# Third image in the order of the second, taps of the row pairs copied by two engines, mean of x added in the copy of x1

## What was changed

Three parts.

1. The blocks of the row pairs are copied by two engines: ScalarE copies the first two (256 columns) behind `gn1_std(1, 0, 1)` and ahead of the first map, VectorE the third (128 columns) in the old place, after waiting for ScalarE's. The first convolution waits for both.
2. The third image (b = 2) gets the order of the second: `second_image` becomes `early_image(b, par)` and is called for images 1 and 2 (`EARLY` is `range(1, 3)`); on ScalarE the left differences of image 2 move ahead of its positive parts.
3. `copy_natural` adds the mean of x as a bias operand, with the function Identity in place of the copy. The shift of the output then lacks the mean of x: it becomes att times `rstd_offset`, which is (vals1 - mv1) * vals0 on four columns and is computed by VectorE ahead of its wait for the last vector. At the end there are three small operations instead of four; the shift no longer depends on `ar`.

```diff
@@ScalarE
             gn1_std(1, 0, 1)
+            act.wait_ge(wtrans, 1)
+            nc.scalar.copy(wt[:, 0:2, :].rearrange("p a n -> p (a n)"), ps[:, 5, 0:2 * P]).then_inc(pairs_ok, 1)
             act.wait_ge(gn1_ok, 1)
             fill_gmap(0)
...
-                if b == 1:
-                    left_differences(1, 1)
+                if b in EARLY:
+                    left_differences(b, b % 2)
                 positive_parts(b, b % 2)
...
-                    if b > 1:
+                    if b not in EARLY:
                         left_differences(b, b % 2)
                     far_mask(b - 1)
...
-                nc.scalar.copy(x1[:, j], ps[:, NAT_BANK[j % 3], 0:Q]).then_inc(nat_ok, 1)
+                nc.scalar.activation(x1[:, j], ps[:, NAT_BANK[j % 3], 0:Q], ACT.Identity,
+                                     bias=mv1[:, j // 2, 0:1]).then_inc(nat_ok, 1)
@@TensorE
-                    pe.wait_ge(pairs_ok, 1)
+                    pe.wait_ge(pairs_ok, 2)
@@VectorE
             dve.wait_ge(wtrans, 1)
-            v.tensor_copy(wt[:, 0:3, :].rearrange("p a n -> p (a n)"), ps[:, 5, 0:3 * P]).then_inc(pairs_ok, 1)
+            dve.wait_ge(pairs_ok, 1)
+            v.tensor_copy(wt[:, 2, :], ps[:, 5, 2 * P:3 * P]).then_inc(pairs_ok, 1)
...
+            def early_image(b, par):
+                h, g = hrow[:, par], hrow[:, 1 - par]
+                dve.wait_ge(along, 4 * b)
+                v.tensor_tensor(vd[:], g[:, 0], g[:, 1], ALU.subtract).then_inc(across, 1)
+                dve.wait_ge(across, 2 * b - 1)
+                v.tensor_tensor(vd[:], vd[:], ab[:, 1 - par, 0], ALU.mult).then_inc(across, 1)
+                dve.wait_ge(across, 2 * b)
+                v.tensor_tensor(xd[:, b - 1], vd[:], g[:, 1], ALU.add).then_inc(image_done, 1)
+                dve.wait_ge(left_ok, b + 1)
+                dve.wait_ge(pos_ok, b + 1)
+                v.copy_predicated(rows3(h), ...).then_inc(along, 1)
+                differences(b + 1, 1 - par)
...
-            second_image()
-            for b in range(2, B - 1):
-                image_step(b, b % 2)
+            for b in range(1, B - 1):
+                if b in EARLY:
+                    early_image(b, b % 2)
+                else:
+                    image_step(b, b % 2)
...
+            v.tensor_tensor(rstd_offset[:], vals[:, 1], mv1[:, :, 0], ALU.subtract).then_inc(rstd_offset_ok, 1)
+            dve.wait_ge(rstd_offset_ok, 1)
+            v.tensor_tensor(rstd_offset[:], rstd_offset[:], vals[:, 0], ALU.mult).then_inc(rstd_offset_ok, 1)
             dve.wait_ge(vec_ps, 1)
...
-            link(v.tensor_tensor(ar[:], att[:], vals[:, 0], ALU.mult))
-            then(v.tensor_tensor(c1[:], ar[:], vals[:, 1], ALU.mult))
-            v.tensor_scalar(s1[:], ar[:], 1.0, None, ALU.add)
+            dve.wait_ge(rstd_offset_ok, 2)
+            then(v.tensor_tensor(ar[:], att[:], vals[:, 0], ALU.mult))
+            then(v.tensor_tensor(c1[:], att[:], rstd_offset[:], ALU.mult))
             wait()
-            v.tensor_tensor(c1[:], c1[:], mv1[:, :, 0], ALU.add).then_inc(out_scale_ok, 1)
+            v.tensor_scalar(s1[:], ar[:], 1.0, None, ALU.add).then_inc(out_scale_ok, 1)
```

More of the change, by code:

```diff
@@ L45, in deform_conv_then_covariance_attention @@
     STATS = 6
+    EARLY = range(1, 3)
     x_pair = x.rearrange("(t par) c h w -> (par c) t (h w)", par=2)
@@ L109, in deform_conv_then_covariance_attention @@
         count = sb("far_count", [P, 1])
+        rstd_offset = sb("rstd_times_offset", [P, T])
         most = sb("far_images_and_places_beyond_two", [1, 1])
@@ L290, in deform_conv_then_covariance_attention @@
         att_ps = sem("attention_in_psum")
+        rstd_offset_ok = sem("rstd_times_offset_ready")
         out_scale_ok = sem("out_scale_ready")
@@ L1002, in image_step @@
                     largest_offset()
-            def second_image():
-                h, g = hrow[:, 1], hrow[:, 0]
-                dve.wait_ge(along, 4)
+            def early_image(b, par):
+                h, g = hrow[:, par], hrow[:, 1 - par]
+                dve.wait_ge(along, 4 * b)
                 v.tensor_tensor(vd[:], g[:, 0], g[:, 1], ALU.subtract).then_inc(across, 1)
-                dve.wait_ge(across, 1)
-                v.tensor_tensor(vd[:], vd[:], ab[:, 0, 0], ALU.mult).then_inc(across, 1)
-                dve.wait_ge(across, 2)
-                v.tensor_tensor(xd[:, 0], vd[:], g[:, 1], ALU.add).then_inc(image_done, 1)
-                dve.wait_ge(left_ok, 2)
-                dve.wait_ge(pos_ok, 2)
-                v.copy_predicated(rows3(h), windows(rows(pos[:, 1, 1, :]), 3, 0).bitcast(i32),
-                                  windows(dx[:, 1, 0:HH, 1:1 + W], 3, MC - 1)).then_inc(along, 1)
-                differences(2, 0)
-                dve.wait_ge(along, 5)
-                v.copy_predicated(h[:, 0], pos[:, 1, 0, :].bitcast(i32), h[:, 2]).then_inc(chosen, 1)
-                dve.wait_ge(above_ok, 2)
-                v.copy_predicated(rows(mrow[:, 1]), rows(pos[:, 1, 0, :]).bitcast(i32),
-                                  hmap[:, 1, 2:2 + HH, 1:1 + W]).then_inc(chosen, 1)
-                dve.wait_ge(chosen, 3)
-                dve.wait_ge(off_ok, 2)
-                v.tensor_tensor(h[:, 0:2], h[:, 0:2], windows(off[:, 1, :, 1], 2, 0), ALU.mult).then_inc(along, 1)
-                dve.wait_ge(abs_ok, 2)
-                v.tensor_tensor(far[:, 1], ab[:, 1, 0], ab[:, 1, 1], ALU.max).then_inc(far_ok, 1)
-                dve.wait_ge(along, 6)
-                v.tensor_tensor(rows(h[:, 1]), rows(h[:, 1]), hmap[:, 1, 1:1 + HH, 1:1 + W],
@@ new lines, in early_image @@
+                dve.wait_ge(across, 2 * b - 1)
[4 more added lines that the diff above has]
+                dve.wait_ge(pos_ok, b + 1)
+                v.copy_predicated(rows3(h), windows(rows(pos[:, par, 1, :]), 3, 0).bitcast(i32),
+                                  windows(dx[:, par, 0:HH, 1:1 + W], 3, MC - 1)).then_inc(along, 1)
@@ new lines, in early_image @@
+                differences(b + 1, 1 - par)
+                dve.wait_ge(along, 4 * b + 1)
+                v.copy_predicated(h[:, 0], pos[:, par, 0, :].bitcast(i32), h[:, 2]).then_inc(chosen, 1)
+                dve.wait_ge(above_ok, b + 1)
+                v.copy_predicated(rows(mrow[:, par]), rows(pos[:, par, 0, :]).bitcast(i32),
+                                  hmap[:, b, 2:2 + HH, 1:1 + W]).then_inc(chosen, 1)
+                dve.wait_ge(chosen, 2 * b + 1)
+                dve.wait_ge(off_ok, b + 1)
@@ L1030, in second_image @@
+                v.tensor_tensor(h[:, 0:2], h[:, 0:2], windows(off[:, b, :, 1], 2, 0), ALU.mult).then_inc(along, 1)
+                dve.wait_ge(abs_ok, b + 1)
+                v.tensor_tensor(far[:, b], ab[:, par, 0], ab[:, par, 1], ALU.max).then_inc(far_ok, 1)
+                dve.wait_ge(along, 4 * b + 2)
+                v.tensor_tensor(rows(h[:, 1]), rows(h[:, 1]), hmap[:, b, 1:1 + HH, 1:1 + W],
                                 ALU.add).then_inc(along, 1)
-                dve.wait_ge(chosen, 4)
@@ L1032, in second_image @@
-                v.tensor_tensor(h[:, 0], h[:, 0], mrow[:, 1], ALU.add).then_inc(along, 1)
+                dve.wait_ge(chosen, 2 * b + 2)
+                v.tensor_tensor(h[:, 0], h[:, 0], mrow[:, par], ALU.add).then_inc(along, 1)
             def zero_far(g, b0, b1):
```

## What the kernel has to compute

```python
x = x + deform(group_norm(x))        # 32 groups of 2 channels
x = x + attention(group_norm(x))
```

## The kernel as it stood

| | us |
|---|---|
| median of 3 runs | 100.12 (99.66 to 100.27) |
| the profiled execution | 100.33 |
| its span in the trace | 98.1 |
| busy: TensorE | 83.1 (85%) |
| busy: VectorE | 77.7 (79%) |
| busy: ScalarE | 63.9 (65%) |
| busy: GpSimd | 17.3 (18%) |

### Profiler output for the unedited kernel

The page is one execution under the profiler, slowest core; times in us unless marked ns, Lnnn a source line. Parts: engine busy times, 40 slices in busy tenths (PEclk is TensorE's granted clock), DMA queues, the critical chain, the costliest instruction groups (busy, mean ns, idle before and its releaser), DMA issues.

```text
span 98.1 us, 2359 instructions
## 1 busy us (share of the span) xinstructions
PE 83.1 (85%) x873; PEld 58.4 (60%) x873; DVE 77.7 (79%) x262; ACT 63.9 (65%) x141; POOL 17.3 (18%) x41
## 2 busy tenths in 40 slices
PE   5995999999999999999980399999899999898200
PEld 4873655455545554555650289999788888786200
DVE  6659859998699999999999999889945548764420
ACT  2328369995999899877889789249222237784440
POOL 7964997000000000000000482000000000000000
PEclk9999999999999999999998557999999999999555
DMA  2584741989969695693030005000000000000066
GB/s 39 201 260 145 171 136 36 199 262 233 231 176 198 184 189 179 145 246 120 0 120 3 0 0 170 0 0 0 0 7 0 0 3 7 0 0 7 0 246 235
DMA packets 5483, 10.18 MB, mean 104 GB/s; under 512 B 1216, under 2 KB 2272, under 8 KB 5472
## 3 DMA queue, kind: packets, MB, share of 16 engines
q1 hardware_dynamic: 4784, 9.29, 34.6%
q0 software_dynamic: 528, 0.45, 1.8%
q10 hardware_dynamic: 160, 0.30, 1.0%
HBM read 1.92 MB, written 5.14 MB: 72 GB/s over the span
## 4 chain that ended last, share of the span: by engine, by line
PE 41%; DVE 35%; ACT 9%; issue 6%; DMA 4%; ACTq 1%; DVEq 0%
PE ps L702 15%; PE ps L736 7%; DVE rows_at_x L976 6%; PE ps L839 5%; PE ps L780 4%; DMA x_pairs<-in_x_dram 4%; ACT relu_out L610 3%; DVE rows_at_x L991 3%; PE ps L746 3%; DVE rows_at_x L985 3%; DVE row_difference L971 3%; DVE rows_at_x L997 2%; DVE largest_abs_offset L965 2%; DVE neighbour_row L987 2%; DVE rows_at_x L1000 2%
## 5 line engine op out<-in xcount | busy, mean ns | idle before, releaser
L702 PE MATMUL ps<-gmap,w_off_taps 128*64 128x288 f32 (+1 forms) x384 | 38.3, 414 | 1.1 <-DVE w_off_taps L945 1.1
L702 PEld LDWEIGHTS ps<-gmap,w_off_taps 128*64 128x64 f32 (+1 forms) x384 | 19.7, 133 | 18.8 <-issue 6.1
L495 ACT COPY rows_at_x<-x_differences 128x864 f32<-128x864 f32 x8 | 7.3, 916 | 3.2 <-DVE x_differences L953 2.1
L442 POOL DMA_INDIRECT slot_offset<-offset_scratch,gather_rows x1 | 2.1, 2068 | 38.4 <-DVE gather_rows L1056 38.4
L976 DVE COPY_PREDICATED rows_at_x<-positive_offsets,x_differences 128x864 f32<-128x864 int32 x7 | 8.3, 1184 | 0.4 <-ACT positive_offsets L506 0.4
L506 ACT ACTIVATE positive_offsets<-ps 128x576 f32<-128x576 f32 x8 | 5.2, 650 | 4.0 <-PE ps L702 4.0
L488 ACT ACTIVATE gmap<-x_pairs,gn_shift,gn_rstd 64x576 f32<-64x576 f32 x8 | 7.0, 879 | 0.5 <-DVE gn_shift L935 0.4
L736 PEld LDWEIGHTS ps<-ident,x_pairs 128*96 128x96 f32 x48 | 6.7, 198 | 0.4 <-issue 0.4
L736 PE MATMUL ps<-ident,x_pairs 128*96 128x128 f32 x48 | 6.9, 316 | 0.0
L520 ACT ACTIVATE abs_offsets<-offsets 128x576 f32<-128x576 f32 x8 | 6.6, 826 | 0.2
L746 PE MATMUL ps<-w_pw_blocks,relu_out 128*96 128x128 f32 x48 | 6.3, 281 | 0.0
(11 more groups left out here) (209 smaller groups left out, 169.2 us busy)
## 6 DMA issues: line engine op xcount, KB each, us to landing
offset_scratch<-offsets SPq DMA_DIRECT2D x8, 288.0 KB, 3.3
hmap<-gmap SPq DMA_DIRECT2D x16, 98.0 KB, 2.5
gmap_scratch<-gmap SPq DMA_DIRECT2D x8, 196.0 KB, 3.2
gmap<-gmap SPq DMA_DIRECT2D x7, 189.0 KB, 2.8
x_pairs<-in_x_dram SPq DMA_DIRECT2D x4, 288.0 KB, 3.4
out_dram<-result SPq DMA_DIRECT2D x4, 288.0 KB, 2.6
w_off_natural<-in_L_conv_w_off_dram ACTq DMA_DIRECT2D x2, 144.0 KB, 3.8
w_natural<-in_L_conv_w_dram POOLq DMA_DIRECT2D x4, 2.0 KB, 2.4
```

The costliest lines, as they stand in the source:

```text
L495: nc.scalar.copy(rows3(hrow[:, par]), windows(dx[:, par, 0:HH, 0:W], 3, MC - 1)).then_inc(left_ok, 1)
L702: return mm(ps[out, 2 * par + chunk, 0:Q], wt[rows, slot, out], conv_window(gmap[rows, b], at, NP), start=start, stop=stop)
```

## Forecast, written ahead of the run

TensorE's start was taken to bound everything up to the third image's offsets, VectorE's resumption everything after. -0.27 - 0.27 + 0.21 - 0.12 = -0.45 us from 100.12 gave 99.67 us; range 99.5 to 100.3, wider 99.0 to 100.5.

## On the chip

New time over old: 0.9939, so faster.

The changed kernel takes 99.39 us in the median of 20 runs (99.09 to 101.22), the kernel before 100.25 us (99.3 to 101.38, 20 runs). The ratio of the two is 0.9939, 95% interval 0.9912 to 0.9966: 0.6 us faster. The profiled execution took 99.38 us, span 97.2, against 100.33 and 98.1.

The account below looks back on a forecast made before the run.

Parts of the forecast that it names:

- the cover: ScalarE's idle 0.42 us ahead of the first map, said to be almost exactly as long as the 0.38 us tap copy.
- The new wait: VectorE, ahead of L965 of the fourth image: a wait of about 0.6 us for ScalarE's absolute offsets.
- +0.21: Eight natural copies with a bias operand, 0.106 us each: 0.05 each for fifth and sixth, 0.11 for the eighth.
- -0.12: The end, from attention product to result: 0.47 us instead of 0.59, as the shift no longer needs the product.
- the two figures that I weighed: Cost of a bias operand on a ScalarE copy: 0.106 us by a pair of rows, about 93 ns by the Trainium skill.
- rival A: L736 block: clock returns earlier against the work, block ends up to 0.59 us sooner, 99.1 us; chance 0.14.
- rival B: L736 block: clock returns later against the work, costing 0.42 us per microsecond, up to +1.7, 101.3 us; chance 0.07.
- a span that moves with the clock in L736: One of three signs named beforehand that would show the forecast wrong, at the block of 48 TensorE records; no size given.

Follow-up runs that it names:

- e10: Changed kernel with one idle product instead of five at TensorE's start: 101.55 us (6 runs), ratio 1.0119 to the kernel before.
- e11: Changed kernel with the fourth image in the early order and 13 idle products in TensorE's pause: 99.37 us, ratio 0.9901 to the kernel before.
- e8: Changed kernel with all three row-pair blocks copied by ScalarE, none by VectorE: 99.55 us, ratio 0.9962 to the kernel before.
- e6: Changed kernel with the fourth image in the early order as well: 99.61 us, ratio 0.996 to the kernel before.
- e2: Kernel before with only the third image's new order (part 2): 99.61 us, ratio 0.9959 to the kernel before.
- e9: Kernel before with one idle product instead of five at TensorE's start: 100.97 us, ratio 1.0029 to the kernel before.
- e5: Changed kernel with 13 idle products in TensorE's pause: 99.28 us, ratio 0.9935 to the kernel before.
- e4: Kernel before with 13 idle products in TensorE's pause: 100.04 us, ratio 0.9991 to the kernel before without them.
- e12: As e11, with all three row-pair blocks copied by ScalarE: 99.30 us, ratio 0.9919 to the kernel before.
- e1: Kernel before with only the row-pair taps copied by two engines (part 1): 99.83 us, ratio 0.9968 to the kernel before.
- e3: Kernel before with only the mean as bias and the shorter end (part 3): 100.59 us, ratio 1.0026 to the kernel before.
- e7: Changed kernel with images 1 to 6 all in the early order: 101.36 us (7 runs), ratio 1.0148 to the kernel before.

## Review

### Why the prediction was right

**Part 1**: 0.27 us forecast, 0.27 measured at the first convolution record, in the change and alone. ScalarE's copy was put at 6.72 to 7.10 and lay at 6.65 to 7.02 in an execution that was 0.10 early. What I wrote of the cover, that it is as long as the work, is what e10 shows, and e11's profile with the warm-up in place: once the transposes are late the cover is gone and so is the gain. (The slope of ScalarE's copies is 0.84 ns a column by the rows, not 0.82; it changes nothing.) The split was not the best one: with all three blocks on ScalarE (e8) the first record came another 0.16 us earlier.

**Part 2**: 0.90 at the third image's last step, 0.27 left at the fourth's wide copy. Measured 0.27 in the change (0.64 - 0.37) and 0.31 alone. The new wait is 0.49 us by the trace's idle time; my 0.6 counted from when the next step could start, 28.75 + 0.43 = 29.18, and is 0.57 by the same count. Taking the wait away in e6 gave 0.20 us more at the gather rows, not the 0.63 between 0.90 and 0.27, since the early order itself costs 0.33 us an image (5.46 from one wide copy to the next, against 5.13); that leaves 0.30.

**Part 3**: +0.21 and -0.12. Measured +0.19 and -0.12 by the pieces, +0.04 over the whole stretch. The bias costs 0.10 us a copy, between the two figures that I weighed.

**The clock, and luck**: the forecast of the gain, 0.45 us, is smaller than the measured 0.6; the interval of the measurement, 0.3 to 0.9 us, holds it. The median itself, 99.39, lies below the 99.5 to 100.3 that the terms of the sum allowed and inside the wider 99.0 to 100.5. The profiled pair differs by 0.95 us: 0.10 from the landing of x, 0.54 from parts 1 and 2, 0.25 from the clock in the block, less 0.04 of part 3, which makes 0.85 at the first result; the last 0.10 lie behind it and outside the span. The three parts are thus worth 0.50 us, and the rest of the pair's difference is no merit of theirs.

That the runs, too, gained more than 0.5 us fits the groups of the clock: 13 of the 20 runs of the changed kernel are in the upper one, and of the 93 runs of before in the experiments 37. A quarter of the runs moved by some 0.8 us would be 0.2 us (an estimate from the last section). Whether the change moves runs to the upper group, or these 20 were lucky, is not shown; the clocks of the 20 runs of before beside them are not known.

What I put into rival A with 0.14 thus happened in this execution, and rival B in those of e2, e6, e8, e9 and e10 (8.46 to 8.85 us from the counts' block to the product, against 7.78 in the changed kernel and 8.13 before). One thing that I had named as a sign of being wrong did show, a span that moves with the clock in L736; the mechanism of the three parts holds beside it. The step that was mis-sized is rival A's price: I took the whole of 0.59 between 63.84 and 63.25. The product itself started at 63.68, and it needs 0.05 behind VectorE, so there were 0.38; and since it then takes 0.38 instead of 0.28, only 0.28 of them reach VectorE.

### What to carry to other kernels

A stall that a reordering removes is worth only what the next late engine leaves: write down when each input of the following steps is ready, and the remainder can be read off before anything is built. Work that is moved into an engine's idle time ahead of a shared signal inherits the signal's own inputs; check that they are early in a slow start too, not only in the one profile at hand. And where a block of matrix products lies behind a pause, a difference of a microsecond between two profiles may be the clock's: compare many runs, sorted by their mean granted clock, before a change is called better or worse. Filling the pause holds the clock, but read what comes last then: here it was another engine, which came 0.2 us later than before.

### What the runs showed of the hardware

The mean granted clock of an execution falls into groups, and the time goes with it. Of the 20 runs of the changed kernel, 13 had 0.943 or more, with a median of 99.29 us, and 7 had 0.933 or less, with 100.22. Of the 29 runs of before beside e5 to e8, 11 had 0.945 or more (99.59) and 18 had 0.934 or less (100.26). Part 1 alone gave 0.29 us in the upper group (99.64 against 99.93) and 0.04 in the lower (100.57 against 100.61); part 2 alone gave 0.44 and 0.38. These groups are small (7 and 4 runs of part 1, 8 and 4 of part 2). With the pause filled (e4, e5, e11, e12) the mean granted clock is 0.960 to 0.976 in all runs but the one of 164.27 us, which has 1.00.

The profiled executions tie the groups to the block behind the pause. From the start of the counts' block, in us:

| profiled executions | mean granted clock | VectorE's moments | product | VectorE's reading |
|---|---|---|---|---|
| changed kernel, e1, e3 | 0.946 to 0.961 | 7.50 to 7.52 | 7.77 to 7.78 | 8.19 to 8.20 |
| pause filled: e4, e5, e11, e12 | 0.966 to 0.974 | 7.69 to 7.70 | 7.96 to 7.97 | 8.38 to 8.39 |
| before, e7 | 0.926 to 0.927 | 7.48 to 7.49 | 8.02 to 8.13 | 8.34 to 8.45 |
| e2, e6, e8, e9, e10 | 0.930 to 0.933 | 7.48 to 7.69 | 8.46 to 8.85 | 8.78 to 9.16 |

So with the clock held VectorE reads the product at 8.38, which is 0.19 us later than with an early return of the clock, 0.07 earlier than in the profiled execution of the kernel before, and up to 0.8 earlier than with a late return. That fits the ratios of e4 and e5, which show no gain. The groups say nothing of the start: the transposes take 1.74 to 1.77 us in executions of both.

GpSimd's two operations on a two-column tile took 0.20 and 0.31 us in one execution and 0.42 and 0.44 in another (changed kernel, e2), with the same code. The rows show a pattern: in all 14 profiled executions, each of these operations that took more than 0.20 us started while VectorE was in one that reads two tiles, and ended 0.04 to 0.10 us behind it. In e2 the two end at 59.00 and 59.52, VectorE's at 58.94 and 59.43; in the changed kernel the second ends at 58.83, VectorE's at 58.73. That GpSimd waits there for VectorE is read from these times; no run tests it.
